# Cross-attention and a quantised FFN on one core per batch: the last two units of attention cut by query tile, the first tile's FFN begun inside the last one

## The chip, the cores and the metric

One Trainium2 chip, all eight cores. Each core computes one batch on its own; no data passes between cores. The metric is device time in microseconds (us) of the slowest core.

## The reference

For one batch: x is 256 queries x 256, ctx is 1601 keys x 128, 16 heads of width 128.

```python
xl = (x - mean) / sqrt(var + eps)
q, k, v = xl @ Wq, ctx @ Wk, ctx @ Wv            # 16 heads of 128
q, k = rmsnorm(q) * gq, rmsnorm(k) * gk          # over each head's 128
x = x + (softmax(q k^T / sqrt(128)) v) @ Wo
h = bitlinear158(layernorm(x), w1, b1)           # 256 -> 1024
h = layer_norm(gelu(silu(h)), ln_g, ln_b)
x = x + bitlinear158(h, w2, b2)                  # 1024 -> 256
# bitlinear158: rows rms-normed and rounded to 8 bits by their largest value,
# weights rounded to -1, 0, 1 by their mean absolute value
```

## The kernel before

Keys are never projected into K for the scores: each head's normalised query goes through Wk turned (`through_wk`), so that all heads score against the context itself; the K projection (`("k", t, g)` jobs) is made only for its norms, whose inverse roots `rk` are the scale of the exponential. Likewise V and Wo are multiplied into one matrix per head (`wv_wo`). fp32 values are split into two bf16 parts, and `product` makes one fp32-like product of three bf16 matmuls (lines 1129 to 1131).

**Units and steps.** Attention runs in 8 units of 2 heads x 256 queries, 512 columns each. A unit walks over 13 key tiles of 128 keys (the last has 65): 104 steps, n = 13u + t. A step has on TensorE `scores(n)` (three matmuls) and `weighted(n)`, which adds the weighted context to bank 4: three bf16 matmuls, or one fp32 matmul (L1283, two records) for the tiles in `f32_tiles`; on ScalarE two exponentials of 256 columns (L527), since each head has its own scale column; on VectorE the low part of the exponentials (`p_lower`, L679, left out for fp32 tiles) and the running sum (`add_up`, L857).

**Order.** TensorE's loop takes in iteration n: `scores(n+3)`, the jobs of `AT[n]`, `weighted(n)`. `scores(n+3)` waits for exponential n-1 (a ring of four banks). ScalarE and VectorE take the readers of the jobs of `AT[n]` three iterations later, in their own iteration n+3, after exponential n+3 (ScalarE), or between `p_lower(n+3)` and `add_up(n+3)` (VectorE). Every engine works strictly in its own order. Jobs: `q`, `k` (projections), `turn` (query transposed), `wk` (through Wk), `wvo`, `den` (sums of the exponentials), `out` (a unit's output through V Wo, added to x by `take_out`, L881). ScalarE copies bank 4 after a unit (`copy_o`) in iteration 13u+15, and from iteration 80 on it rounds the FFN's weights in eight pieces of 1024 columns, one at each even iteration (`ternary`, L557 and L560).

**Start.** The q projection's squares are summed on ScalarE, VectorE turns them into inverse roots (`q_scales`), scales the first two heads, and then prepares the product of the norm weights gq and gk (`scales_and_guard`, 128 partitions); `turn`, `k`, `wk` jobs follow.

**End.** After the last unit both query tiles go through the FFN, step by step interleaved: norm and rounding (`ffn_front`), scale (`ffn_scale1`), up projection, bias, silu by tanh, gelu with its table load, layer norm, rounding, down projection, `ffn_out` and the store.

## Time and profile before

| | us |
|---|---|
| median of 3 runs (271.28 to 272.88) | 271.87 |
| the profiled execution | 271.38 |
| span of its slowest core, number 3 (the cores span 266.1 to 269.5) | 269.5 |
| TensorE busy in that span | 241.9 (90%) |
| VectorE busy | 224.9 (83%) |
| ScalarE busy | 216.7 (80%) |
| GpSimd busy | 11.0 (4%) |

A busy TensorE is not one at its peak: matmul records overlap by part of their length, so what a matmul costs is the distance from its start to the next one's. The same holds for ScalarE and VectorE records that follow each other without a wait. The profiled execution lasts 1.9 us longer than the span of its slowest core.

### The profile page before, as it was taken

To read this page: it belongs to the slowest core of one execution; us is meant where nothing else is said; L and a number is where in the kernel's file an instruction comes from. 1 tells how busy PE (TensorE), PEld (TensorE's weight loads), DVE (VectorE), ACT (ScalarE), POOL (GpSimd) and SP (SyncE) were. 2 spreads that over 40 slices of the span, in tenths; PEclk is the share of its full clock that TensorE was granted. 3 is DMA by queue.
4 is the path that set the end of the run, shared out by engine and by line. 5 is a ranking of instruction groups with operands and counts; after the bars stand their busy time and mean duration, and the time that the engine had idled before them with its cause. 6 is when DMAs were issued, how large, how long until landed. Compare 5 with 4: busy or idle time off the path is not lost.

```text
span 269.5 us, 4297 instructions; the slowest of 8 cores (266.1 to 269.5 us)
## 1 busy us (share of the span) xinstructions
PE 241.9 (90%) x1200; PEld 116.6 (43%) x1200; DVE 224.9 (83%) x511; ACT 216.7 (80%) x755; POOL 11.0 (4%) x21
## 2 busy tenths in 40 slices
PE   8495999998999999999899999999999999948183
PEld 3132444453455444544464445545555445423031
DVE  2339759999899768699798799999998989898995
ACT  0485799999978899899968968889799996537663
POOL 2210600000000000000000000000000000000300
PEclk9886899999999999999999999999999999997688
DMA  6899950000000000000000001920000000000001
GB/s 128 256 273 339 326 171 0 1 2 0 0 5 0 0 0 1 2 0 2 2 0 0 2 1 22 365 84 0 0 4 0 1 0 2 0 0 0 1 2 39
DMA packets 5893, 13.71 MB, mean 51 GB/s; under 512 B 429, under 2 KB 2926, under 8 KB 5358
## 3 DMA queue, kind: packets, MB, share of 16 engines
q1 hardware_dynamic: 5582, 13.31, 15.9%
q8 instruction: 10, 0.16, 0.2%
q10 hardware_dynamic: 288, 0.13, 0.2%
q14 instruction: 13, 0.11, 0.1%
HBM read 13.17 MB, written 0.26 MB: 50 GB/s over the span
## 4 chain that ended last, share of the span: by engine, by line
PE 57%; DVE 16%; ACT 14%; issue 7%; DMA 3%; POOL 1%; DVEq 0%; SPq 0%; ACTq 0%; POOLq 0%
PE bank L1129 17%; PE bank L1131 16%; PE bank L1130 16%; ACT squares_out L471 8%; ACT p_f L527 4%; DMA wq_all<-in_Wq 3%; DVE acc L857 3%; PE bank L1283 2%; DVE p_lo L679 2%; PE bank L1172 1%; PE bank L1209 1%; DVE p_f L959 1%; PE bank L1169 1%; PE bank L1168 1%; DVE p_f L985 1%
## 5 line engine op out<-in xcount | busy, mean ns | idle before, releaser
L527 ACT ACTIVATE p_f<-bank,guard,rk 128x256 f32<-128x256 f32 (+1 forms) x208 | 109.1, 600 | 17.8 <-PE bank L1131 16.8
L679 DVE TENSOR_TENSOR p_lo<-p_f 128x512 bf16<-128x512 f32 (+1 forms) x97 | 67.2, 695 | 16.9 <-ACT p_f L527 15.3
L471 ACT ACTIVATE squares_out<-bank 128x128 bf16<-128x128 f32 x224 | 61.0, 337 | 3.4 <-PE bank L1131 3.4
L857 DVE TENSOR_TENSOR acc<-acc,p_f 128x512 f32<-128x512 f32 (+1 forms) x88 | 60.1, 683 | 1.0
L471 ACT ACTIVATION_READ_ACCUMULATOR squares_out<-bank 128x1 f32 x224 | 54.7, 271 | 0.0
L1131 PE MATMUL bank<-qp_hi,cT_lo 128*128 128x512 bf16 (+1 forms) x104 | 39.3, 378 | 0.0
L1130 PE MATMUL bank<-qp_lo,cT_hi 128*128 128x512 bf16 (+1 forms) x104 | 39.3, 378 | 0.0
L1129 PE MATMUL bank<-qp_hi,cT_hi 128*128 128x512 bf16 (+1 forms) x104 | 39.2, 377 | 0.0
L1129 PE MATMUL bank<-p_f,c_hi 128*128 128x512 bf16 (+1 forms) x97 | 37.6, 388 | 0.7 <-ACT o_f L443 0.5
L1131 PE MATMUL bank<-p_f,c_lo 128*128 128x512 bf16 (+1 forms) x97 | 37.6, 387 | 0.0
L1130 PE MATMUL bank<-p_lo,c_hi 128*128 128x512 bf16 (+1 forms) x97 | 36.6, 377 | 0.0
L1129 PE MATMUL bank<-wk_f,cT_hi 128*128 128x512 bf16 x52 | 20.9, 402 | 5.2 <-issue 2.4
L1131 PE MATMUL bank<-wk_f,cT_lo 128*128 128x512 bf16 x52 | 20.9, 402 | 0.0
L1130 PE MATMUL bank<-wk_lo,cT_hi 128*128 128x512 bf16 x52 | 20.4, 392 | 0.0
L1130 PEld LDWEIGHTS bank<-qp_lo,cT_hi 128*128 128x128 bf16 (+1 forms) x104 | 10.1, 97 | 14.8 <-issue 2.3
L1331 PE MATMUL bank<-zeros,identb 128*128 128x512 bf16 x35 | 10.5, 458 | 6.4 <-DVEq L986 6.4
L1129 PEld LDWEIGHTS bank<-qp_hi,cT_hi 128*128 128x128 bf16 (+1 forms) x104 | 10.2, 98 | 13.3 <-issue 1.7
L1131 PEld LDWEIGHTS bank<-qp_hi,cT_lo 128*128 128x128 bf16 (+1 forms) x104 | 10.1, 97 | 12.3
L1131 PEld LDWEIGHTS bank<-p_f,c_lo 128*128 128x128 bf16 (+1 forms) x97 | 9.3, 96 | 12.6
L881 DVE SCALAR_TENSOR_TENSOR x_res<-bank,rec,x_res 128x256 f32<-128x256 f32 x32 | 13.9, 478 | 0.6 <-PE bank L1131 0.5
L1129 PEld LDWEIGHTS bank<-p_f,c_hi 128*128 128x128 bf16 (+1 forms) x97 | 9.4, 97 | 10.4 <-ACT o_f L443 1.4
L1130 PEld LDWEIGHTS bank<-p_lo,c_hi 128*128 128x128 bf16 (+1 forms) x97 | 9.4, 97 | 9.0 <-issue 0.3
(183 smaller groups left out, 346.4 us busy)
## 6 DMA issues: line engine op xcount, KB each, us to landing
wq_all<-in_Wq SPq DMA_DIRECT2D x4, 512.0 KB, 14.8
wo_f<-in_Wo SPq DMA_DIRECT2D x1, 2048.0 KB, 18.8
wk_f<-in_Wk SPq DMA_DIRECT2D x4, 256.0 KB, 10.7
wvT<-in_WvT SPq DMA_DIRECT2D x1, 1024.0 KB, 14.1
wq_all<-in_w1T SPq DMA_DIRECT2D x1, 1024.0 KB, 6.6
wq_all<-in_w2T SPq DMA_DIRECT2D x1, 1024.0 KB, 9.4
ctx_f<-in_ctx SPq DMA_DIRECT2D x1, 768.0 KB
wkT_f<-in_WkT SPq DMA_DIRECT2D x1, 768.0 KB, 13.3
```

The source lines that it names most:

```text
L471: ins = act.activation(squares_out[:, n % 2, h], src[:, h], ACT.Square, accum_out=sums[:, j:j + 1])
L527: e = act.activation(p_f[0:rows, t, q], bank[0:rows, s, q], ACT.Exp, scale=rk[0:rows, g, at + j:at + j + 1], bias=guard[0:rows, 1:2])
L679: dve.tensor_tensor(dst, src, hi, ALU.subtract).then_inc(made, 1)
L857: dve.tensor_tensor(acc[0:rows, u % 2, :], a, p_f[0:rows, t, :], ALU.add).then_inc(added, 1)
L881: ins = dve.scalar_tensor_tensor(out=x_res[:, c % QT, :], in0=bank[:, bank_at(i), j * DIM:(j + 1) * DIM], scalar=rec[:, u % 2, c:c + 1], i ...
L959: dve.scalar_tensor_tensor(out=f_b[:, t, cols], in0=f_b[:, t, cols], scalar=1.0, in1=f_a[:, t, cols], op0=ALU.add, op1=ALU.mult).then_inc( ...
L985: yield from link(dve.scalar_tensor_tensor(out=f_b[:, t, :], in0=f_b[:, t, :], scalar=f_z[:, col], in1=lnb_bc, op0=ALU.mult, op1=ALU.add))
L1129: pe.matmul(dst, a_hi, b_hi, start=start, stop=False)
L1130: pe.matmul(dst, a_hi, b_lo, start=False, stop=False)
L1131: return pe.matmul(dst, a_lo, b_hi, start=False, stop=stop)
L1283: last = pe.matmul(dst, ctx_f[0:rows, t, :], p_f[0:rows, t, :], start=start, stop=stop)
L1331: pe.matmul(bank[:, b, :], identb[:], zeros[:], start=True, stop=True)
```

## The change

The last two units, 6 and 7, no longer hold two heads of both query tiles but four heads (12 to 15) of one query tile each: unit 6 the first tile, unit 7 the second. With four heads there are four exponentials of 128 columns to a step instead of two of 256. The jobs of heads 14 and 15 (`turn` 7, `wk` 7) stand two iterations earlier, `wvo` 7 five iterations before unit 7. The first tile's x is complete after `out` 6, so `den` 6, `out` 6 come at iterations 91, 92 and 93 (before: 93, 95, 97), and behind them new jobs: `f` (turn the rounded first tile) in iteration 95, `up` in 96 and 97. VectorE runs `ffn_front(0)` and `ffn_scale1(0)` as filler from its iteration 96, five steps an iteration, `ffn_hidden_in(0, .)` in 99 and 100, silu in 102 and 103; ScalarE copies the turned tile in 98 and takes tanh in 100 and 101. Unit 7 has eight fp32 key tiles instead of two. The two additions of `take_out` in units 6 and 7 fall on the same tile and are chained. After the units only the second tile goes through norm, up projection and silu. The second bias is added on VectorE, not GpSimd; the second tile is rounded on VectorE, not ScalarE.

At the start, gq and gk are loaded as one row of one partition each, without waiting for x; their product and the guard are worked out on that row ahead of the jobs and spread to 128 partitions by two small matmuls (`spread_g`); a first Exp on ScalarE stands ahead of the jobs; the inverse roots of the first two heads are worked out as soon as their squares are there (`q_pair_scales`), the other two later.

```diff
+    BY_TILE = U - 2
...
-    BUSY = (8, 8, 14, 5)
+    BUSY = (14, 8, 14, 5)
...
-        AT[B - 6].append(("turn", 2 * g + 1, 0))
-        AT[B - 3].append(("wk", 2 * g + 1, 0))
+        by_tile = 2 * g >= BY_TILE
+        AT[B - (8 if by_tile else 6)].append(("turn", 2 * g + 1, 0))
+        AT[B - (5 if by_tile else 3)].append(("wk", 2 * g + 1, 0))
     for u in range(U):
-        AT[u * NT + (11 if u == 0 else 7 if u < 5 else 0)].append(("wvo", u, 0))
+        AT[LAST * NT - 5 if u == LAST else u * NT + (11 if u == 0 else 7 if u < 5 else 0)].append(("wvo", u, 0))
         if u:
-            AT[u * NT + 2].append(("den", u - 1, 0))
-            AT[u * NT + 4].append(("out", u - 1, 0))
-            AT[u * NT + 6].append(("out", u - 1, 1))
+            early = u == LAST
+            AT[u * NT + (0 if early else 2)].append(("den", u - 1, 0))
+            AT[u * NT + (1 if early else 4)].append(("out", u - 1, 0))
+            AT[u * NT + (2 if early else 6)].append(("out", u - 1, 1))
+    F_AT = LAST * NT + 4
+    AT[F_AT].append(("f", 0, 0))
+    AT[F_AT + 1].append(("up", 0, 0))
+    AT[F_AT + 2].append(("up", 0, 1))
...
-        return () if u < 5 else (3, 6, 9) if u == 5 else (4, 9)
+        return () if u < 5 else (3, 6, 9) if u == 5 else (4, 9) if u == 6 else (2, 3, 5, 6, 8, 9, 11, 12)
...
+        g_row, g_both = sb("g_row", [1, 2 * D]), sb("g_both", [P, 2])
+        g_most, g_guard = sb("g_most", [1, 1]), sb("g_guard", [1, 1])
+        g_col, guard = g_both[:, 0:1], g_both[:, 1:2]
...
-                if kind == "q":
-                    if g and t == 0:
+                if kind == "q" and g:
+                    if t == 0:
...
+                        if kind == "q" and g == 0 and j == 1:
+                            ins.then_inc(q_half_squared, 1)
+                            copy(qf[:, t, :], src).then_inc(q_copied, 1)
...
-                g, at = u // 2, 4 * t + u % 2 * 2
-                for j in range(2):
-                    q = slice(j * SQ, (j + 1) * SQ)
+                g, at, n = (u // 2, 4 * t + u % 2 * 2, 2) if u < BY_TILE else (G4 - 1, 4 * t, 4)
+                for j in range(n):
+                    q = slice(j * W // n, (j + 1) * W // n)
                     e = act.activation(p_f[0:rows, t, q], bank[0:rows, s, q], ACT.Exp,
-                                       scale=rk[0:rows, g, at + j:at + j + 1], bias=guard[0:rows, 1:2])
+                                       scale=rk[0:rows, g, at + j:at + j + 1], bias=guard[0:rows])
                 e.then_inc(expd, 1)
...
-            act.wait_ge(ld["x"], 16)
-            act.dma_start(g_rows[:, 0, :], gq.partition_broadcast(P)).then_inc(ld["g"], 16)
-            act.dma_start(g_rows[:, 1, :], gk.partition_broadcast(P)).then_inc(ld["g"], 16)
+            act.dma_start(g_row[0:1, 0:D], gq.partition_broadcast(1)).then_inc(ld["g"], 16)
+            act.dma_start(g_row[0:1, D:], gk.partition_broadcast(1)).then_inc(ld["g"], 16)
+            act.wait_ge(zeros_made, 1)
+            act.activation(warm[:], zeros[:, 0:1], ACT.Exp)
...
+                if n - LAG - F_AT in (2, 3):
+                    tanh(0, n - LAG - F_AT - 2)
...
-            act.activation(warm[:], guard[:, 1:2], ACT.Gelu)
-            quantise_second()
-            for t in range(QT):
-                q1_turned(t)
-            for c in range(FH):
-                tanh(0, c)
+            act.activation(warm[:], guard, ACT.Gelu)
             gelu(0)
+            variance(0)
+            q1_turned(1, TURN1_BANK)
             for c in range(FH):
                 tanh(1, c)
-            variance(0)
             gelu(1)
...
+            def q_pair_scales(p):
+                if p == 0:
+                    dve.wait_ge(q_half_squared, QT)
+                else:
+                    q_summed(0)
+                c = slice(2 * p, 2 * p + 2)
+                n2, r, n = (a.rearrange("p (t h) -> p t h", t=QT)[:, :, c] for a in (n2q[:, 0, :], rq[:, 0, :], nq[:]))
+                for t in range(QT):
+                    ins = dve.tensor_scalar(n2[:, t, :], n2[:, t, :], ROOT_ROOM / D, ln_v[:, t:t + 1], ALU.mult, ALU.add)
+                yield from link(ins)
+                yield from rsqrt(r, n2, n)
+                dve.sem_inc(rq_first if p == 0 else rq_made, 1)
...
-                    ins = dve.scalar_tensor_tensor(out=x_res[:, c % QT, :], in0=bank[:, bank_at(i), j * DIM:(j + 1) * DIM],
-                                                   scalar=rec[:, u % 2, c:c + 1], in1=x_res[:, c % QT, :], op0=ALU.mult, op1=ALU.add)
+                    t = c % QT if u < BY_TILE else u - BY_TILE
+                    ins = dve.scalar_tensor_tensor(out=x_res[:, t, :], in0=bank[:, bank_at(i), j * DIM:(j + 1) * DIM],
+                                                   scalar=rec[:, u % 2, c:c + 1], in1=x_res[:, t, :], op0=ALU.mult, op1=ALU.add)
+                    if u >= BY_TILE and j == 0:
+                        whole(link(ins))
...
+            whole(scales_and_guard())
             for i in range(len(BEFORE)):
                 do_job(i)
                 if JOBS[i] == ("x", QT - 1, 0):
                     cT_lower(0)
                     wk_lower0()
                 elif JOBS[i] == ("q", QT - 1, 0):
-                    whole(q_scales(0))
+                    g_taken()
+                    whole(q_pair_scales(0))
                     normalise_first()
-                    whole(scales_and_guard())
                 elif JOBS[i] == ("k", 1, 0):
                     cT_lower(1)
                 elif JOBS[i] == ("turn", 0, 0):
-                    early = k_scales(0, K_PART, 0)
+                    early = both(k_scales(0, K_PART, 0), q_pair_scales(1))
...
+                if n == F_AT + 1:
+                    fill = chain(fill, front_and_scale(0))
+                for _ in range(5 if n > F_AT else 3):
                     next(fill, None)
+                if n - LAG - F_AT in (4, 5):
+                    ffn_silu(0, n - LAG - F_AT - 4)
             whole(fill)
+            bias2(0)
             for i in range(i, len(JOBS)):
                 do_job(i)
-            whole(both(front_and_scale(0), front_and_scale(1)))
-            for t in range(QT):
-                for c in range(FH):
-                    ffn_hidden_in(t, c)
-                if t == 0:
-                    for c in range(FH):
-                        ffn_silu(0, c)
-            mean = ffn_mean(0)
-            next(mean)
-            ffn_silu(1, 0)
-            whole(mean)
-            ffn_silu(1, 1)
+            front = ffn_front(1)
+            for _ in range(4):
+                next(front)
+            whole(ffn_mean(0))
+            whole(front)
+            bias2(1)
+            whole(both(ffn_scale1(1), ffn_root(0)))
             whole(ffn_centre(0))
-            whole(both(ffn_root(0), ffn_mean(1)))
-            whole(both(ffn_y(0), ffn_centre(1)))
-            whole(both(ffn_root(1), ffn_scale2(0)))
-            last = ffn_y(1)
-            for _ in range(3):
-                next(last)
-            whole(both(last, ffn_scale2(1)))
+            for c in range(FH):
+                ffn_hidden_in(1, c, UP_BANK[c])
+            for c in range(FH):
+                ffn_silu(1, c)
+            y = ffn_y(0)
+            next(y)
+            whole(ffn_mean(1))
+            whole(ffn_centre(1))
+            whole(both(y, ffn_root(1)))
+            whole(both(ffn_y(1), ffn_scale2(0)))
+            whole(ffn_scale2(1))
...
+            def spread_g():
+                pe.wait_ge(g_halves, 2)
+                pe.wait_ge(consts, 1)
+                pe.matmul(bank[:, G_BANK, 0:1], g_row[0:1, 0:D], ones[0:1, 0:1], start=True, stop=True)
+                pe.matmul(bank[:, G_BANK, 1:2], ones[0:1, :], g_guard[:], start=True, stop=True).then_inc(g_spread, 1)
...
+                elif kind == "f":
+                    q1_turned(0, bank_at(i))
...
+                elif kind == "f":
+                    bank_free(i)
+                    ffn_turn1(0, bank_at(i))
+                elif kind == "up":
+                    ffn_up(0, bank_free(i), b)
...
+                dst, q_hi, q_lo = bank[0:rows, s, :], qp_hi[:, u % 3, :], qp_lo[:, u % 3, :]
+                if u >= BY_TILE:
+                    dst = dst.rearrange("p (c q) -> p c q", c=4)
+                    q_hi, q_lo = (a[:, 0:2, :].rearrange("p s (a t q) -> p (s a) t q", a=2, t=QT)[:, :, u - BY_TILE, :] for a in (qp_hi, qp_lo))
                 if n >= S_RING:
...
-                    pe.wait_ge(qp_lo_made, u + 1)
-                product(bank[0:rows, s, :], cT_hi[:, t * P:t * P + rows], cT_lo[:, t * P:t * P + rows],
-                        qp_hi[:, u % 3, :], qp_lo[:, u % 3, :]).then_inc(scored, 1)
+                    pe.wait_ge(qp_lo_made, u + 1 if u < BY_TILE else U)
+                product(dst, cT_hi[:, t * P:t * P + rows], cT_lo[:, t * P:t * P + rows], q_hi, q_lo).then_inc(scored, 1)
...
             pe.wait_ge(expd, STEPS)
             keep_busy(BUSY[0], BUSY_BANK[0])
-            for t in range(QT):
-                ffn_turn1(t)
-            for t in range(QT):
-                for c in range(FH):
-                    ffn_up(t, c)
+            ffn_turn1(1, TURN1_BANK)
+            for c in range(FH):
+                ffn_up(1, bank[:, UP_BANK[c], :], c)
```

## Rows read from the trace of the kernel before

**Rows 1.** Windows view, core 3: sixth and seventh unit, what follows, two start/end windows; busy us (x), then PEclk

```profile
192.80:214.01 21.21, 21.21 (x111) 10.63 (x109) 19.62 (x37) 20.21 (x35) 0.00 (x0) 1.00 0.01 2
214.01:235.12 21.11, 20.57 (x103) 9.74 (x101) 19.23 (x34) 15.87 (x31) 0.00 (x0) 1.00 0.00 1
235.12:269.50 34.38, 18.41 (x99) 8.61 (x99) 28.61 (x104) 19.57 (x36) 2.24 (x2) 0.83 0.02 8
...
20.00:30.00 10.00, 6.99 (x24) 3.09 (x25) 8.86 (x26) 5.59 (x29) 1.04 (x1) 0.66 1.00 342
...
240.00:250.00 10.00, 5.87 (x20) 2.14 (x20) 8.94 (x40) 6.53 (x13) 0.00 (x0) 0.83 0.00 0
```

**Rows 2.** Timeline, ScalarE, unit 6: start us, us, engine, line, operation

```profile
199.46 0.61 ACT L443 ACTIVATE wvo_hi<-bank 128x512 bf16<-128x512 f32 x1
199.94 1.05 ACT L527 ACTIVATE p_f<-bank,guard,rk 128x256 f32<-128x256 f32 x2
200.84 1.19 ACT L560 ACTIVATE wT<-wq_all,round_down 128x1024 bf16<-128x1024 f32 x1
201.88 1.98 ACT L527 ACTIVATE p_f<-bank,guard,rk 128x256 f32<-128x256 f32 x4
203.69 1.30 ACT L557 ACTIVATE wq_all<-wq_all,round_up,w_inv 128x1024 f32<-128x1024 f32 x1
204.82 2.03 ACT L527 ACTIVATE p_f<-bank,guard,rk 128x256 f32<-128x256 f32 x4
```

**Rows 3.** Source view of L471 and L464: ns min/median/max of the squares

```profile
L471 ACT ACTIVATE squares_out<-bank x224: 262/317/523, 13.9 to 167.0; 128x128 bf16<-128x128 f32 x112
...
L464 ACT ACTIVATE sq<-bank x4: 595/629/739, 18.3 to 31.0; 128x512 f32<-128x512 f32 x4
```

**Rows 4.** Timeline, TensorE, unit 7: an output job, an fp32 tile, scores, a bf16 tile

```profile
224.53 0.27 PE L1131 MATMUL bank<-wvo_hi,o_lo 128*128 128x256 bf16 x1
224.64 1.02 PE L1283 MATMUL bank<-p_f,ctx_f 128*128 128x512 f32 x2
225.50 0.38 PE L1129 MATMUL bank<-qp_hi,cT_hi 128*128 128x512 bf16 x1
...
226.15 0.39 PE L1129 MATMUL bank<-p_f,c_hi 128*128 128x512 bf16 x1
```

**Rows 5.** Timeline, VectorE, unit 6: its three recurring operations

```profile
208.54 0.69 DVE L857 TENSOR_TENSOR acc<-acc,p_f 128x512 f32<-128x512 f32 x1
209.14 0.87 DVE L881 SCALAR_TENSOR_TENSOR x_res<-bank,rec,x_res 128x256 f32<-128x256 f32 x2
209.92 0.69 DVE L857 TENSOR_TENSOR acc<-acc,p_f 128x512 f32<-128x512 f32 x1
```

**Rows 6.** Timeline after the units: norm, rounding, turning, copy

```profile
238.81 0.75 DVE L925 BATCH_NORM_STATS2 f_st<-x_res 128x6 f32<-128x256 f32 x2
...
242.13 0.29 DVE L917 TENSOR_SCALAR f_q<-xln 128x256 bf16<-128x256 f32 x1
...
242.48 0.29 PE L1293 MATMUL bank<-identb,f_q 128*128 128x128 bf16 x2 [3.24 <-DVE f_q L917]
...
242.84 0.86 ACT L443 ACTIVATE f_q1T<-bank 128x256 bf16<-128x256 bf16 x2
```

**Rows 7.** Timeline of the start: VectorE's chain, TensorE's wait, the first exponential

```profile
17.49 0.36 DVE L773 TENSOR_SCALAR n2q<-n2q,ln_v 128x4 f32<-128x4 f32 x2 [3.91 <-ACT squares_out L471]
...
20.50 0.29 DVE L699 TENSOR_TENSOR g_rows<-g_rows 128x128 f32<-128x128 f32 x1
...
22.03 0.68 DVE L755 TENSOR_REDUCE n2k<-sq 128x4 f32<-128x512 f32 x1
...
24.08 0.74 DVE L825 SCALAR_TENSOR_TENSOR qT_lo<-bank,g_col,qT_hi 128x512 bf16<-128x512 f32 x1
...
30.09 1.02 ACT L527 ACTIVATE p_f<-bank,guard,rk 128x256 f32<-128x256 f32 x2
```

**Rows 8.** Timeline of the end: VectorE

```profile
260.14 1.28 DVE L985 SCALAR_TENSOR_TENSOR p_f<-p_f,f_z,wk_f 128x1024 f32<-128x1024 f32 x1
```

More of the change, by code:

```diff
@@ L215, in xattn_ffn @@
         p_flat = p_f[:].rearrange("p t w -> p (t w)")
-        f_a, f_b, junk = (p_flat[:, i * QT * F:(i + 1) * QT * F].rearrange("p (t f) -> p t f", t=QT) for i in range(3))
+        junk = p_flat[:, 0:QT * F].rearrange("p (t f) -> p t f", t=QT)
+        f_a, f_b = (wq_all[:].rearrange("p (t e f) -> p t e f", t=QT, e=2)[:, :, e, :] for e in range(2))
         f_q2T = wk_lo[:].rearrange("p (t k q) -> p t k q", t=QT, k=FC)
@@ L311, in job_read @@
                     "wvo": lambda: (wvo_lo_made, a + 1), "den": lambda: (rec_made, a + 1),
-                    "out": lambda: (out_taken, 2 * a + b + 1), "weights": lambda: (w_meaned, 1)}[kind]()
-        TURN1_BANK = (0, 1)
-        UP_BANK = ((2, 3), (0, 1))
+                    "out": lambda: (out_taken, 2 * a + b + 1), "f": lambda: (f_q1T_made[0], 1),
+                    "up": lambda: (f_h_made[0], b + 1), "weights": lambda: (w_meaned, 1)}[kind]()
+        TURN1_BANK = 1
+        UP_BANK = (0, 1)
         TURN2_BANK = ((2, 3), (0, 1))
@@ L319, in xattn_ffn @@
         BUSY_BANK = (3, 7)
+        G_BANK = 7
         Q_CUT = (0, 5)
@@ L676, in whole, with both @@
                     pass
+            def both(a, b):
+                for _ in a:
+                    next(b, None)
+                    yield
+                yield from b
             def lower(dst, src, hi, made):
@@ L1043, in front_and_scale @@
                 yield from scale
-            def both(a, b):
-                for _ in a:
-                    next(b, None)
-                    yield
-                yield from b
             def adds_at(n):
@@ L1337, in _ @@
             for i in range(len(BEFORE)):
+                if i == G_BANK:
+                    pe.wait_ge(g_made, 1)
                 do_job(i)
+                if JOBS[i] == ("q", QT - 1, 0):
+                    spread_g()
             pe.wait_ge(consts, 2)
```

88 lines of the change are left out of this document (39 added, 49 removed).

## The prediction

> **What bounds the kernel now.** Read first the windows of the last two units and of what follows [rows 1]. Unit 6 lasts 21.2 us with TensorE busy throughout, ScalarE for 20.2 and VectorE for 19.6; unit 7 lasts 21.1 us with ScalarE busy for 15.9 only, because the weight rounding is over; then come 34.4 us in which VectorE is busy for 28.6. So there are two places to look at: two units in which ScalarE stands just behind TensorE, and a tail that hangs on VectorE. Then read ScalarE's timeline [rows 2] for what one more instruction costs it, TensorE's [rows 4] and VectorE's [rows 5] for the same, and the start [rows 7].
>
> The price of an instruction is the distance to the next start. ScalarE: two exponentials take 0.90 (199.94 to 200.84), four 1.81, so 0.45 each; a copy of 512 columns 0.48; a rounding piece 1.04 or 1.13 in turn [rows 2]. TensorE: a bf16 tile or the scores 0.65 (225.50 to 226.15), so 0.22 a matmul; an fp32 tile 0.86; an output matmul 0.11 [rows 4]. VectorE: 0.60 for 512 columns, 0.78 for the pair of x additions [rows 5].
>
> **1. Four exponentials of 128 columns for two of 256.** No row shows an exponential of 128 columns. Squares of 128 and of 512 columns last 262 and 595 ns at least [rows 3]: 0.87 ns a column, 0.11 us for 128. So an exponential of 128 columns should cost 0.45 - 0.11 = 0.34 us, and a step 1.36 instead of 0.90. Bounds: 0.22 each (half of 0.45, a step as before) and 0.45 (no saving, a step of 1.81). I take 0.34, by the columns, since copies and rounding pieces fit the same line. The Trainium skill ("ScalarE: Activation LUTs", "What ACT_TABLE_LOAD costs") gives an ACTIVATE 186 ns + 0.833 a column, 93 for each pointer operand, and lets neighbours overlap by 93. By that page, as an estimate, 128 columns with a pointer scale and bias cost 0.39, a step 1.54; the trace has 0.45 for 256 columns where the page gives 0.49, so the rows are a little cheaper.
>
> ScalarE's ledger of unit 6: 13 x 1.36 = 17.7; copy of bank 4, wvo 6 and now wvo 7: 3 x 0.48 = 1.4; three pieces of each kind, 6.5. Sum 25.6 us against 21.2 now: **+4.4**. TensorE needs about 20 and VectorE less, so ScalarE is the bound and nothing hides this. Without the cover that ScalarE's idle 1 us gave, every piece counts.
>
> **2. turn 7 and wk 7 two iterations earlier.** Scores of unit 6 (issued in iteration 75) now need the low part of wk 7's result, which VectorE makes in its iteration 76, before: in 73. TensorE waits for a copy on ScalarE and one VectorE operation of 0.60 behind the exponential. I take **+0.7**, between 0 (ScalarE is ahead) and 1.5.
>
> **3. Unit 7.** Count from its first exponential, T = 0. ScalarE: five exponential steps 6.8, pieces 1.13 + 1.04, copy 0.48: exponential 95 ends at 9.5. TensorE has waited once meanwhile: out 6 in iteration 92 needs the copy that ScalarE makes in its iteration 93, some 3 us idle, which it has to spare as it runs ahead of ScalarE. Then VectorE, which does everything of its iterations 95 to 97 in order before the rounded tile is there: p_lower 95 (0.6), four additions to x, each pair chained, 2 x 0.9 = 1.8 (0.78 a pair unchained [rows 5]), add_up 95 to 97 (1.8), and the front of tile 0. Two fronts interleaved take 3.6 us from 238.81 to 242.42 [rows 6]; one alone lies between half of it and all of it; I take 2.6. Sum 6.8. Job f makes TensorE wait for that in iteration 95, ahead of weighted 95 and scores 99. From the rounding to the copied tile another 0.8 (242.42, copy from 242.84 for 0.4) [rows 6], overlapping weighted 95 (0.65), then scores 99 (0.65) and 0.2 to the exponential: exponential 99 starts some 8.5 us after 95 ended, at 18.0. ScalarE has only exponentials 96 to 98 and a copy to do, 4.4 us. So **4.2 us of stall** that neither ScalarE nor TensorE fills; queued behind the waiting transposes are weighted 95 and every later score, and ScalarE waits for these in its exponential 99. That the ring of scores is three deep is why it can't be passed.
>
> After it TensorE has scores 99 to 103 (5 x 0.65 = 3.3), up (4 x 0.22 = 0.9), six fp32 tiles (5.2) and two others (1.3): 10.7 us from 17.2, so bank 4 is complete at 27.9 and its copy starts at 28.1, against 21.1 now [rows 1]: **+7.0**. The six further fp32 tiles (0.21 each on TensorE) take 6 x 0.60 from VectorE, of which the front uses 2.6 and bias and silu 2.6.
>
> **4. The clock.** TensorE idled 3.24 us at 242.48 [rows 6], and the window 240 to 250 was granted 0.83, so 3.4 us at 1.2 GHz; after the waits of the start the window 20 to 30 was granted 0.66, 6.8 us [rows 1]. Idle times of about 3 and 4.4 us in unit 7 look like these. 3.4 us at half clock in a stretch that TensorE bounds cost **+1.7** (0 to 3.4).
>
> **5. The tail**, from the copy of bank 4. Before, tile 1's last scaling (L985) starts at 260.14 [rows 8], 25.0 after 235.12. After, on VectorE: x complete at 3.9 (before 3.7; silu of tile 0 and the chaining hold it by 0.2); front of tile 1 with the mean of tile 0 2.9; bias 0.3; ten pairs of small operations 2.2; centring 1.3; bias and silu of one tile 2.7; scaling 1.3; mean 0.4; centring 1.3; maximum, small ones and root 2.8. Sum 19.1. What follows is as before, 9.4, plus 1.0 because on ScalarE the second tile's squares now stand behind the first's rounding. 29.5 for 34.4 us: **-4.9** (-3 to -6.5). The fronts, biases and silus of one tile are what goes; two additions of a bias come from GpSimd.
>
> **6. The start.** The scale chain begins when two heads' squares are there, not four: it starts at 17.49 now [rows 7], four squares of 0.25 us earlier afterwards, -1.0. The g operations, 20.50 to 22.03 (1.5 us), go from between; they run at about 6 us, under the wait for Wq. turn_lower (24.08) then waits for ScalarE, which copies the turned queries when its squares of the K tiles are done, about 21.3, so it starts at about 22.1: -2.0, and somewhat more if TensorE, idling less, keeps its full clock. q_pair_scales(1) costs VectorE about 0.3. I take **-2.3** at the first exponential (30.09) and all that follows; bounds 0 (late weights of a full DMA queue eat it) and -4. Loading one row, the first Exp ahead of the jobs and spread_g are hidden by the wait for Wq and cost nothing on the path (0.3 us of matmuls if not).
>
> **Sum**: -2.3 + 0.7 + 4.4 + 7.0 + 1.7 - 4.9 = +6.6 us on the profiled 271.4 (span 269.5 and 1.9 around it): 278.0. The median shown is 0.5 above the profiled execution; I say **278.3**.
>
> **Rivals.**
> A. *The stall of job f doesn't form*, because the front is quicker or falls into gaps. Unit 7 is then ScalarE's sum: 17.7 + 2.2 + 0.5 + 0.3 + two tanh 1.0 and the last tile 1.0 = 22.7, +1.6 instead of +7.0, no clock loss: 271.5. For it: VectorE has idle time in unit 7 today. Against: the chain of 6.8 us stands in program order behind exponential 95.
> B. *Faster: short exponentials overlap*, 0.22 each. The place is L527 in 26 steps; it decides from about 0.25 each, where TensorE is the bound of unit 6 again. Item 1 and 2 go to 0; unit 7 keeps the stall, VectorE's 6.8 us behind an earlier exponential 95 (7.8): +5.1. -2.3 + 5.1 - 4.9 = -2.1: 269.7. For it: TensorE and VectorE operations of few columns do overlap their neighbours. Against: [rows 2], where the cost beyond the columns is 0.23 for 256 and no less for 1024.
> C. *tanh between exponentials changes the table twice*, four loads: about 283.5. In the trace tanh (L579) and gelu share one loaded table. The Trainium skill ("ScalarE: Activation LUTs", "Table sets: the hidden batching unit") puts tanh in exp's set as well; no row here shows that.
> D. In between: a shorter stall or a start that gives 3 to 4 us: 273.5 to 275.
> The change may also fail to shorten the start (DMA): 280.5, within the range of the first.
>
> **Chances.** The likeliest case 0.54, with its own range 275 to 282; A 0.15, B 0.12, C 0.04, D 0.15. A measurement tells about 0.5% (1.4 us). Faster than 270.5: B and a little of A, 0.14; within: most of A, 0.13; slower 0.73. The range takes A, D and the upper bounds in: 270.8 to 282.
>
> **What would show it.** Right: a step of four exponentials lasting 1.3 to 1.4 us; ScalarE without idle time in unit 6; a TensorE wait of 4 us or more released by L917 in unit 7 and a reduced clock behind it; copy of bank 4 to the end 29 to 30 us; first exponential at 27 to 28.5. Wrong: steps under 1.1 us; the first tile's rounding done before TensorE comes to job f; table loads among the exponentials.

## The result and the profile after

The changed kernel takes 278.12 us (median of 4 runs, 276.58 to 280.31); the kernel before took 271.57 us beside it. The ratio is 1.0257, 95% interval 1.0206 to 1.0308: slower by 2.6%. Some executions fall in a slower state (e5_two_fp32 has one of 308.76 us beside three of 282.65 to 285.88); the times and ratios here are of the others. The prediction said 278.3, and it named the right stages. But its terms are not all right: what one claimed too much, others claimed too little.

The profiled execution took 279.24 us, 1.1 above the median. From its page, the span, the busy times and the row of TensorE's clock in 40 slices:

```profile
span 277.4 us, 4356 instructions; the slowest of 8 cores (272.4 to 277.4 us)
...
PE 247.3 (89%) x1204; PEld 117.9 (43%) x1204; DVE 225.0 (81%) x519; ACT 227.0 (82%) x806; POOL 9.1 (3%) x19
...
PEclk9989999999999999999999999999999959999768
```

The page can't say where the time went: a busy TensorE of 89% hides two stages with other limits. The windows of core 2 (unit 6, unit 7, what follows; then one piece of the start and one of unit 7; columns as in [rows 1]) can:

```profile
191.86:217.65 25.79, 23.93 (x116) 11.14 (x114) 19.29 (x37) 25.79 (x62) 0.00 (x0) 1.00 0.00 1
217.65:246.56 28.91, 22.35 (x90) 9.99 (x90) 20.71 (x48) 23.12 (x60) 0.00 (x0) 0.88 0.00 1
246.56:277.40 30.84, 19.76 (x99) 9.08 (x99) 25.85 (x87) 16.77 (x31) 0.00 (x0) 0.81 0.03 9
...
20.00:30.00 10.00, 7.86 (x41) 3.56 (x39) 9.19 (x34) 8.35 (x44) 2.12 (x2) 1.00 1.01 322
...
220.00:230.00 10.00, 6.24 (x25) 3.20 (x26) 5.30 (x11) 8.36 (x21) 0.00 (x0) 0.66 0.01 2
```

Against [rows 1]: unit 6 was 21.2 us with TensorE busy throughout and is 25.8 with ScalarE busy throughout. Unit 7 was 21.1 and is 28.9, with no engine busy throughout: something waits on something. The end has become 3.6 us shorter. The half clock (1.2 GHz) that stood at 20 to 30 us has gone, and 6.8 us of it appear in unit 7.

All stages, in us, by the same four marks in each kernel's trace (first exponential, first of unit 6, first of unit 7, copy of bank 4). Each entry is the median of the eight cores, except the last column, which is the slowest core's span.

| kernel | to first exponential | units 0-5 | unit 6 | unit 7 | rest | slowest span |
|---|---|---|---|---|---|---|
| before | 28.0 | 162.6 | 21.2 | 21.1 | 34.5 | 269.5 |
| after | 24.3 | 164.0 | 25.8 | 28.9 | 30.4 | 277.4 |
| e1_start | 23.9 | 162.6 | 21.2 | 21.1 | 35.1 | 267.3 |
| e3_wide_exp | 24.0 | 164.0 | 21.1 | 27.3 | 30.2 | 268.9 |
| e7_pool_round | 23.9 | 164.0 | 22.8 | 27.2 | 30.6 | 274.7 |
| e4_f_late | 24.9 | 164.0 | 25.7 | 27.6 | 30.6 | 274.4 |
| e10_copy_early | 23.9 | 164.0 | 25.8 | 25.0 | 30.6 | 271.7 |
| e5_two_fp32 | 23.5 | 164.0 | 25.8 | 34.3 | 31.4 | 280.9 |
| e6_wk7_early | 24.8 | 164.8 | 25.8 | 28.9 or 31.3 | 30.8 | 278.9 |
| e8_start_pool | 23.8 | 162.6 | 22.0 | 20.7 | 35.3 | 266.0 |
| e11_repaired | 23.4 | 164.0 | 23.4 | 22.8 | 30.6 | 267.5 |
| e13_sums_later | 23.6 | 164.0 | 23.1 | 23.7 | 30.8 | 268.1 |

The slowest cores of the two profiles compared, stage by stage: -2.2 + 1.3 + 4.6 + 7.8 - 3.6 = +7.9 us, which is the difference of their spans (277.4 - 269.5) and of their times (279.24 - 271.38).

ScalarE's timeline after (start us, us, engine, line, operation; in brackets the idle time before and who ended it), first in unit 6, then through the hole of unit 7 to bank 4's copy:

```profile
191.86 4.30 ACT L536 ACTIVATE p_f<-bank,g_both,rk 128x128 f32<-128x128 f32 x12 [1.08 <-issue]
195.99 0.66 ACT L447 ACTIVATE o_f<-bank 128x512 f32<-128x512 f32 x1
...
224.74 1.39 ACT L569 ACTIVATE wT<-wq_all,round_down 128x1024 bf16<-128x1024 f32 x1
226.54 1.51 ACT L536 ACTIVATE p_f<-bank,g_both,rk 128x128 f32<-128x128 f32 x4 [0.41 <-PE bank L1162]
...
235.31 0.39 ACT L447 ACTIVATE f_q1T<-bank 128x256 bf16<-128x256 bf16 x1 [0.86 <-PE bank L1342]
236.62 1.51 ACT L536 ACTIVATE p_f<-bank,g_both,rk 128x128 f32<-128x128 f32 x4 [0.93 <-PE bank L1162]
239.94 0.64 ACT L580 ACTIVATE wq_all<-wq_all 128x512 f32<-128x512 f32 x1
246.56 0.66 ACT L447 ACTIVATE o_f<-bank 128x256 f32<-128x256 f32 x2 [1.27 <-PE bank L1332]
247.23 1.28 ACT L646 ACT_TABLE_LOAD   x1
```

Twelve exponentials take from 191.86 to 195.99: 0.34 each, 1.38 a step. The tanh at 239.94 stands between exponentials without a table load; the only load of this stretch comes at 247.23, for gelu. The waits of unit 7 (engine, line, awaited operation: us in total, times, longest):

```profile
PE bank L1160 <- ACT o_f L447: 4.3, 1, 4.3
ACT p_f L536 <- PE bank L1162: 3.7, 5, 1.2
PE bank L1342 <- DVE f_q L949: 2.1, 1, 2.1
```

TensorE waits twice: 4.3 us in iteration 92 for the copy of unit 6's bank, so that out 6 can start, and 2.1 us for the rounded tile of job f. TensorE's timeline behind the first wait, on which item 3 below rests (the second row begins the scores of step 95):

```profile
223.76 0.61 PE L1160 MATMUL bank<-p_f,c_hi 128*128 128x512 bf16 x1 [4.33 <-ACT o_f L447]
...
225.02 0.63 PE L1160 MATMUL bank<-qp_hi,cT_hi 128*128 128x512 bf16 x1
```

VectorE's timeline between the two waits, with the chain that job f waits for:

```profile
228.08 0.69 DVE L687 TENSOR_TENSOR p_lo<-p_f 128x512 bf16<-128x512 f32 x1 [2.25 <-ACT p_f L536]
228.69 1.00 DVE L909 SCALAR_TENSOR_TENSOR x_res<-bank,rec,x_res 128x256 f32<-128x256 f32 x2
...
231.72 0.42 DVE L957 BATCH_NORM_STATS2 f_st<-x_res 128x6 f32<-128x256 f32 x1
...
234.56 0.29 DVE L949 TENSOR_SCALAR f_q<-xln 128x256 bf16<-128x256 f32 x1
```

### The profile page after: what moved, and what is told of

It is laid out like the page before. It is cut to its first block, busy times and chain, and to the rows that moved or that the text cites. A ratio compares the mean times of both kernels' runs of the same rounds, so it can differ in the third digit from the quotient of the medians.

```text
span 277.4 us, 4356 instructions; the slowest of 8 cores (272.4 to 277.4 us)
## 1 busy us (share of the span) xinstructions
PE 247.3 (89%) x1204; PEld 117.9 (43%) x1204; DVE 225.0 (81%) x519; ACT 227.0 (82%) x806; POOL 9.1 (3%) x19
## 4 chain that ended last, share of the span: by engine, by line
PE 40%; ACT 27%; DVE 19%; issue 8%; DMA 3%; POOL 1%; DVEq 0%; SPq 0%; ACTq 0%; POOLq 0%
ACT p_f L536 13%; PE bank L1160 11%; PE bank L1162 10%; PE bank L1161 10%; ACT squares_out L475 8%; DVE acc L884 5%; DMA wq_all<-in_Wq 3%; PE bank L1380 2%; DVE p_lo L687 2%; DVE x_res L909 2%; PE bank L1203 1%; ACT wq_all L566 1%; PE bank L1200 1%; PE bank L1199 1%; DVE wq_all L1006 1%
## 5 line engine op out<-in xcount | busy, mean ns | idle before, releaser
L536 ACT ACTIVATE p_f<-bank,g_both,rk 128x256 f32<-128x256 f32 (+3 forms) x260 | 122.6, 588 | 18.9 <-PE bank L1162 17.4
L687 DVE TENSOR_TENSOR p_lo<-p_f 128x512 bf16<-128x512 f32 (+1 forms) x91 | 63.6, 700 | 23.7 <-ACT p_f L536 22.8
L1160 PE MATMUL bank<-p_f,c_hi 128*128 128x512 bf16 (+1 forms) x91 | 35.8, 393 | 6.5 <-ACT o_f L447 4.3
L1162 PE MATMUL bank<-p_f,c_lo 128*128 128x512 bf16 (+1 forms) x91 | 35.5, 390 | 0.0
L1161 PE MATMUL bank<-p_lo,c_hi 128*128 128x512 bf16 (+1 forms) x91 | 34.6, 380 | 0.0
L1160 PE MATMUL bank<-wk_f,cT_hi 128*128 128x512 bf16 x52 | 20.2, 389 | 3.0 <-DVE wvo_lo L687 1.3
L1162 PE MATMUL bank<-wk_f,cT_lo 128*128 128x512 bf16 x52 | 20.1, 386 | 0.0
L1161 PE MATMUL bank<-wk_lo,cT_hi 128*128 128x512 bf16 x52 | 19.6, 377 | 0.0
L1380 PE MATMUL bank<-zeros,identb 128*128 128x512 bf16 x41 | 13.8, 503 | 4.4 <-DVEq L1020 4.4
L1161 PEld LDWEIGHTS bank<-qp_lo,cT_hi 128*128 128x128 bf16 (+1 forms) x104 | 10.1, 97 | 15.1 <-issue 3.2
L1162 PEld LDWEIGHTS bank<-qp_hi,cT_lo 128*128 128x128 bf16 (+1 forms) x104 | 10.2, 98 | 12.5 <-issue 0.3
L1332 PE MATMUL bank<-p_f,ctx_f 128*128 128x512 f32 (+1 forms) x26 | 13.2, 595 | 0.0
```

The costliest lines, as they stand in the source:

```text
L536: e = act.activation(p_f[0:rows, t, q], bank[0:rows, s, q], ACT.Exp, scale=rk[0:rows, g, at + j:at + j + 1], bias=guard[0:rows])
L687: dve.tensor_tensor(dst, src, hi, ALU.subtract).then_inc(made, 1)
L1160: pe.matmul(dst, a_hi, b_hi, start=start, stop=False)
L1161: pe.matmul(dst, a_hi, b_lo, start=False, stop=False)
L1162: return pe.matmul(dst, a_lo, b_hi, start=False, stop=stop)
L1332: last = pe.matmul(dst, ctx_f[0:rows, t, :], p_f[0:rows, t, :], start=start, stop=stop)
```

## The experiments

All but the first and e8_start_pool are the changed kernel with the edit shown; the diffs show the lines that matter, not all of them. Each ratio is to the kernel before, run on the same chip.

**The start alone.** e1_start is the kernel before with the start's edits of the diff (one row of norm weights, spread_g, q_pair_scales) and nothing of the units or the tail.

```diff
-                    whole(q_scales(0))
+                    g_taken()
+                    whole(q_pair_scales(0))
```

> The kernel before with the start of the changed kernel alone (norm weights as one row, the first Exp early, inverse roots of the first two heads first); units and end as before. Theory: the first exponential comes 2.3 to 3.2 us earlier and nothing behind it changes, 268.4 to 269.3 us. Rival: the start gives less by itself, because units 0 to 5 wait for late weights or k jobs, 270.5 to 271.6 us.

269.06 us, ratio 0.9959 (0.9928 to 0.9991). The first exponential comes 4.1 us earlier on the median core, 2.7 on the slowest (30.1 to 27.4). The granted clock of 20 to 30 us is 1.00 on core 2 where [rows 1] has 0.66. Of the gain 1.1 to 1.8 us reach the time: the slowest core decides, it still has 3.4 us at half clock (12.5 to 15.9 on core 6), and the rest lasts 35.1 us on the median core instead of 34.5. Why the rest grew is open.

**Two exponentials of 256 columns in the last two units.** It leaves out the own scale factors of three of the four heads: two heads share one exponential and take one factor. The rest of the work is the same.

```diff
-                g, at, n = (u // 2, 4 * t + u % 2 * 2, 2) if u < BY_TILE else (G4 - 1, 4 * t, 4)
+                g, at, n = (u // 2, 4 * t + u % 2 * 2, 2) if u < BY_TILE else (G4 - 1, 4 * t, 2)
```

> The changed kernel with two exponentials of 256 columns to a step in units 6 and 7 too; each pair of heads is scaled with one head's factor, so the factors of the others are left out. Theory (ScalarE's instruction count bounds unit 6): unit 6 falls from 25.8 to 21.5 us, unit 7 from 28.9 to about 26.5, since job f still makes TensorE wait; 271 to 273 us in all. Rival (TensorE reading queries in four pieces, or VectorE, is the bound): unit 6 stays over 24 us, 276 or more.

271.64 us, ratio 1.0033 (1.0008 to 1.0059). Unit 6 is back at 21.1 us: all of its +4.6 is the two extra instructions a step. Unit 7 falls only from 28.9 to 27.3 on the median core (windows view, cores 0 and 1, the first begun 0.2 us too early):

```profile
211.10:238.70 27.60, 23.83 (x105) 11.12 (x106) 21.39 (x49) 16.94 (x33) 0.00 (x0) 0.94 0.00 1
```

```profile
208.90:234.70 25.80, 22.33 (x108) 10.60 (x106) 21.19 (x49) 16.77 (x34) 0.00 (x0) 1.00 0.00 1
```

Core 0 has 3.4 us at half clock, from 226.0, 14.7 us into the unit, and core 1 none; between the marks of the table they differ by 1.7 us (27.5 and 25.8).

**Rounding of the FFN weights on GpSimd.** ScalarE loses the scaling pieces, and keeps the others.

```diff
-                    act.activation(w, w, ACT.Identity, scale=w_inv[:, k // 2:k // 2 + 1], bias=round_up[:, 0:1]).then_inc(w_rounded, 1)
+            for k in range(4):      # GpSimd, after w_inverted
+                w = (w1_f, w2_f)[k // 2][:, k % 2 * F:(k % 2 + 1) * F]
+                pool.tensor_scalar(w, w, w_inv[:, k // 2:k // 2 + 1], ROUND, ALU.mult, ALU.add).then_inc(w_rounded, 1)
```

> The changed kernel with the four scaling pieces of the weight rounding on GpSimd instead of ScalarE; the four Sign pieces stay where they are. Theory (ScalarE without gaps in unit 6): unit 6 shortens by three pieces of 1.13 us, 25.8 to 22.4, unit 7 by 0 to 1.1; 273.5 to 275 us. Rival (GpSimd's access to memory slows VectorE, or its pieces come too late for Sign): unit 6 shortens by less than 1.5 us, 277 or more.

274.33 us, ratio 1.015 (1.0087 to 1.0214). Unit 6 lasts 22.8 us (-3.0), unit 7 27.2 (-1.7). So ScalarE's ledger is the bound of unit 6: with three pieces of 1.13 [rows 2] gone, 3.4 us, it shortens by 3.0. Three cores show what a piece at half clock costs; windows of unit 7 on cores 2, 1 and 4:

```profile
209.40:236.50 27.10, 21.57 (x97) 9.95 (x95) 20.53 (x47) 21.57 (x59) 0.00 (x0) 1.00 0.00 1
```

```profile
211.60:238.70 27.10, 23.23 (x97) 10.52 (x95) 20.53 (x47) 21.70 (x59) 0.00 (x0) 0.94 0.00 1
```

```profile
215.20:244.00 28.80, 23.33 (x97) 10.51 (x95) 20.44 (x47) 21.61 (x58) 0.00 (x0) 0.94 0.00 1
```

Core 2 has full clock. Core 1 has 3.4 us at half clock 5.7 us into the unit (217.3) and takes no longer. Core 4 has them 16.7 us in (231.9) and takes 1.7 longer. TensorE's timeline on core 4 has both waits of the unit, for the copy and for job f's tile:

```profile
220.09 0.40 PE L1163 MATMUL bank<-p_f,c_hi 128*128 128x512 bf16 x1 [1.89 <-ACT o_f L451]
...
230.78 0.27 PE L1345 MATMUL bank<-identb,f_q 128*128 128x128 bf16 x2 [3.57 <-DVE f_q L952]
```

Where ScalarE is less behind, the first is 1.9 us for 4.3 and the second 3.6 for 2.1. On this core, and two others, the clock falls behind the second; on three (core 1 among them) behind the first, on two not at all.

**Job f later.** The front of tile 0 begins where it did, and job f and up come in iterations 98 to 100 instead of 95 to 97.

```diff
-    F_AT = LAST * NT + 4
+    FRONT_AT = LAST * NT + 5
+    F_AT = LAST * NT + 7
...
-                if n == F_AT + 1:
+                if n == FRONT_AT:
...
-                for _ in range(5 if n > F_AT else 3):
+                for _ in range(5 if n >= FRONT_AT else 3):
```

> The changed kernel with the jobs f and up three iterations later (98, 99, 100), and with them the copy, tanh, bias and silu; the front of the first tile stays where it is. Theory (TensorE waits in job f for VectorE's rounded tile): the wait of 2.1 us and ScalarE's idle time behind it go, unit 7 falls from 28.9 to about 25.5 us, the tail grows by up to 1 us since silu falls into it, 275 to 276 us. Rival (unit 7 is TensorE's own work with eight fp32 tiles and the up projection): unit 7 stays over 28 us, 278.

276.25 us, ratio 1.021 (1.016 to 1.0259); unit 7 is 27.6, only 1.3 shorter where 3.4 were expected. The waits of its unit 7 (core 1):

```profile
PE bank L1161 <- ACT o_f L448: 4.3, 1, 4.3
...
ACT p_f L537 <- PE bank L1163: 3.6, 4, 1.7
```

The wait for f_q is gone from the list. TensorE's wait for the copy is untouched, and ScalarE's wait for scores has hardly changed: 3.6 us for 3.7.

**The copy of unit 6's bank one iteration earlier**, on top of e4: ScalarE makes it, and VectorE its low part, in iteration 92 rather than 93.

```diff
-                if n >= O_AT and (n - O_AT) % NT == 0:
-                    copy_o((n - O_AT) // NT)
+                for v in units_at(n):      # unit 6 at 92, the others as before
+                    copy_o(v)
```

> The kernel with f and up at 98 to 100, and in addition unit 6's bank copied and split one iteration earlier (92 for 93). Theory (TensorE's wait of 4.3 us for that copy in iteration 92 is not spare, as I had counted it, but part of the path of unit 7): the wait falls to 2.5 us or less and unit 7 from 27.6 to 25.5 to 26 us; 274 to 275 us. Rival (the wait is spare, ScalarE's own work sets unit 7): no change, 276.3.

273.53 us, ratio 1.012 (1.0094 to 1.0147). Unit 7 goes from 27.6 to 25.0 us. Its waits (core 6):

```profile
PE bank L1167 <- ACT o_f L454: 1.8, 1, 1.8
...
ACT p_f L543 <- PE bank L1169: 1.3, 2, 0.9
```

TensorE's wait shrank by 2.5 us (4.3 to 1.8) and the unit by 2.6. Part of it is the clock: on seven of e4's cores 6.8 us of unit 7 are at half clock, here 3.4 on every core. The one core of e4 that also had 3.4 took 26.9, so the wait itself is worth about 1.9. With job f out of the way, it is on the path.

**Two fp32 key tiles in unit 7 instead of eight.**

```diff
-        return () if u < 5 else (3, 6, 9) if u == 5 else (4, 9) if u == 6 else (2, 3, 5, 6, 8, 9, 11, 12)
+        return () if u < 5 else (3, 6, 9) if u == 5 else (4, 9)
```

> The changed kernel with the fp32 tiles of unit 7 as before (4 and 9). TensorE saves 6 x 0.21 = 1.3 us, VectorE gets 6 x 0.6 = 3.6 more, two of them ahead of the rounded tile. Theory (the path of unit 7 runs through VectorE's chain to job f, then through TensorE): about even, unit 7 28.5 to 30 us. Rival (TensorE's sum alone): 27.6.

283.84 us, ratio 1.0502 (1.0446 to 1.0557): unit 7 takes 34.3 us (32.9 to 35.0), 5.4 more, against both the theory and its rival. Its wait for the rounded tile (core 6):

```profile
PE bank L1342 <- DVE f_q L949: 4.3, 1, 4.3
```

The low parts of tiles 96 and 97 now stand in VectorE's queue ahead of the rounding of f's tile, and TensorE's wait for it doubles from 2.1 to 4.3 us. On top, every core but one shows another 6.8 us at half clock around it (the one 3.4). On core 6 the tile is rounded 8.5 us after the end of exponential 95, where the changed kernel takes 6.8, so 1.7 are the chain's; from there to exponential 99 another 1.9 more pass, in a stretch at half clock. The fp32 tiles cost TensorE 0.21 each [rows 4] and save this chain more than that: they belong to the change's good half. The rest of the 5.4 us wasn't taken apart.

**turn 7 and wk 7 two iterations earlier still**, to move them out of the way of unit 6's scores.

```diff
-        AT[B - (8 if by_tile else 6)].append(("turn", 2 * g + 1, 0))
-        AT[B - (5 if by_tile else 3)].append(("wk", 2 * g + 1, 0))
+        AT[B - (10 if by_tile else 6)].append(("turn", 2 * g + 1, 0))
+        AT[B - (7 if by_tile else 3)].append(("wk", 2 * g + 1, 0))
```

> The changed kernel with turn 7 and wk 7 two iterations earlier still (iterations 68 and 71). Theory (the 1.4 us by which the first exponential of unit 6 comes later after the first of all, 164.0 for 162.6 us, are the wait of the scores of unit 6 for wk 7): this stretch returns to 162.6 to 163.0, 277 us in all. Rival (it is the queries read in pieces or more work on ScalarE): it stays at 164.0.

279.57 us, ratio 1.0328 (1.0285 to 1.037). Units 0 to 5 take 164.8 us, not less but 0.8 more: in the stretch ahead of unit 6 (173 to 189 us, core 2) TensorE waits for VectorE's low part of the turned queries instead:

```profile
PE bank L1160 <- DVE qT_lo L852: 1.0, 1, 1.0
```

Unit 7 splits by core: 28.9 us on four, 31.3 on four. Windows of the last 15 us or so of it, core 0 of the slow four, then core 2:

```profile
230.80:247.60 16.80, 14.35 (x52) 6.11 (x50) 12.09 (x31) 10.68 (x30) 0.00 (x0) 0.81 0.00 0
```

```profile
228.30:242.70 14.40, 12.35 (x45) 5.25 (x44) 11.34 (x30) 11.09 (x31) 0.00 (x0) 1.00 0.00 1
```

The same work takes 2.4 us longer at a granted clock of 0.81. All cores run the same program and the counts of instructions are close; the clock is the difference that the profile shows.

**Start and GpSimd rounding on the kernel before.** e8_start_pool is e1_start with the GpSimd edit of e7_pool_round.

> The kernel before with the new start and with the scaling pieces of the weight rounding on GpSimd: units and end as before. Theory: the start's gain (269.1 us) and unit 6 nearer to TensorE's own sum, 20.3 for 21.2 us, together 268 us. Rival: unit 6 is TensorE's own already, 269.1.

268.43 us, ratio 0.9919 (0.9900 to 0.9938). Unit 6 is 0.8 longer, unit 7 0.4 shorter: as [rows 1] had TensorE as the bound of both, ScalarE's relief brought nothing in them. The median is below that of e1_start (0.9959), but the two intervals overlap at 0.993. In its profile no core has a piece at half clock before the first exponential, so its slowest core is there at 25.2 us, where e1_start's is at 27.4. Its median is the lowest of all kernels run, but its interval overlaps those of e1_start and e11_repaired.

**The repaired change.** e11_repaired takes e10_copy_early's two moves and the GpSimd rounding together, and puts ScalarE's second pieces in iterations 82, 84, 86 and 88.

> The kernel with the copy of unit 6's bank at iteration 92 and f and up at 98 to 100, and in addition the scaling pieces of the weight rounding on GpSimd and the four Sign pieces at 82, 84, 86 and 88. Theory: the gains add up, unit 6 25.8 to 23.9 us (three pieces of 1.13 less, one Sign piece more, GpSimd's slowing of VectorE some 0.4), unit 7 25.0 to 23.5 to 24; 270.5 to 271.5 us, no more than the kernel before. Rival (with ScalarE relieved another wait, the rounded tile or TensorE's own sum of 21.1 with idle 1.8, holds unit 7 at 25): 272 us.

269.58 us, ratio 0.9958 (0.9917 to 0.9999). Unit 6 23.4 us, unit 7 22.8, rest 30.6. The windows of unit 7 and TensorE's largest wait (core 0):

```profile
211.00:233.80 22.80, 20.71 (x99) 9.78 (x99) 20.99 (x49) 20.85 (x57) 0.00 (x0) 1.00 0.00 1
```

```profile
PE bank L1171 <- DVE p_lo L697: 1.8, 2, 1.0
```

Three engines are busy for about 21 of 22.8 us, the clock is full, and no wait is above 1.0. Of unit 7's 28.9 us 3.9 went by order alone (e4, e10; part of them by the half clock that went with the waits), and 2.2 more when the two rounding pieces left ScalarE's queue there. So repaired, the change is no slower than the kernel before, but it isn't shown to be faster than the new start alone (e1_start, 0.9959).

**The weight sums later**, on top of e11, to ask whether their bunching costs the 1.4 us ahead of unit 6.

```diff
+    WEIGHTS_AT = 5 * NT + 12
```

> The kernel e11 with the four pieces of weight sums, their job and the rounding three iterations later (sums in ScalarE's iterations 73 to 76 for 70 to 73). Theory (the 1.4 us lost ahead of unit 6 come from turn 7 and wk 7 falling on ScalarE among the weight sums): the stretch from the first exponential to that of unit 6 falls from 164.0 to 163 us or less, unit 6 and 7 stay within 0.5 us; 268.5 to 269 us. Rival (the scores of unit 6 wait for wk 7 whatever ScalarE has to do): 164.0 or more, 269.6.

271.41 us, ratio 1.0005 (0.9964 to 1.0046). Units 0 to 5 are 164.0 as before the edit: the sums are not the cause. Unit 7 is 0.9 longer, which wasn't looked into.

## Why the prediction was right, and where it was not

Each item in the prediction's own numbering, slowest core against slowest core.

**1. Short exponentials.** Forecast 0.34 each, unit 6 25.6 us; measured 0.34 and 25.8. Right, shown by the timeline, by ScalarE's 25.79 busy of 25.79, and by e3_wide_exp, where unit 6 falls to 21.1. The line through squares of 128 and 512 columns [rows 3] gave the cost of a shape that the trace did not have. The estimate of the Trainium skill ("ScalarE: Activation LUTs", "What ACT_TABLE_LOAD costs"), 0.39 and 1.54 a step, would have made unit 6 28 us (13 x 1.54 + 1.4 + 6.5): the measurement decides for the row. Rival B, exponentials that overlap, is excluded.

**2. turn 7 and wk 7.** Forecast +0.7, measured +1.3 (162.7 to 164.0). The bounds were 0 and 1.5; the value taken was half of what came. Neither later weight sums (e13) nor an earlier wk 7 (e6) took it away. The two timelines of TensorE ahead of unit 6 show where it lies. Before, wk 7's six matmuls stand behind the scores of step 78, the first of unit 6:

```profile
191.90 0.38 PE L1129 MATMUL bank<-qp_hi,cT_hi 128*128 128x512 bf16 x1
...
192.55 0.27 PE L1129 MATMUL bank<-qT_hi,wkT_f 128*128 128x256 bf16 x1
```

After, they stand ahead of them:

```profile
184.11 0.27 PE L1160 MATMUL bank<-wvo_hi,o_f 128*128 128x256 bf16 x1 [0.28 <-DVE x_res L909]
...
187.59 0.27 PE L1160 MATMUL bank<-qT_hi,wkT_f 128*128 128x256 bf16 x1
...
190.96 0.38 PE L1160 MATMUL bank<-qp_hi,cT_hi 128*128 128x512 bf16 x1 [0.16 <-DVE qp_lo L687]
```

Apart from the two waits TensorE has no idle time up to the scores of step 78, so the 0.65 us of these matmuls come on top ahead of unit 6, and unit 6, which ScalarE bounds, gives nothing back for them. By the distances between starts the wait for an addition to x costs 0.44 and that for wk 7's low part 0.41. Together 1.5, which is the size of the loss: counted from step 72, where the changed kernel is still 0.1 ahead, it is 1.4. The prediction had only waits in this term and took the work moved ahead of the mark at nothing. That is read from the traces; no kernel was run that removes one of the parts.

**3. Unit 7.** Forecast +7.0, measured +7.8, item 4's clock included. VectorE's chain came as worked out: 6.8 us forecast, 6.8 measured (228.08 to 234.85); from the end of exponential 95 (228.05) to the start of 99 (236.62) 8.6 for 8.5; from there to the copy of bank 4 9.9 for 10.1. In e7_pool_round, too, the copy comes 18.5 us after the end of exponential 95. All the 0.8 us lie ahead of it: exponential 95 ended 10.4 us into the unit, not 9.5. ScalarE would have been free for it at 225.8 (the piece at 224.74 and its 1.04 us) and began at 226.54, as it had to wait for the scores of step 95. TensorE took these up late, behind its wait of 4.3 us ("some 3 us idle" in the prediction), and at half clock: six matmuls from 223.76 to 226.30. At full clock they take 1.3 us [rows 4], and the scores would have been there at about 225.3, in time. This is an estimate from these rows, as no core kept its full clock there. By it the wait alone was to spare up to this place, as the prediction had said, and the half clock behind it was not foreseen there.

The late TensorE also reached job f late, and waited there 2.1 us and not the 4 or more that the prediction named as its sign; in e7_pool_round, with the first wait at 1.9, it is 3.6.

Rival A was wrong in itself: it said that without job f's stall the unit is ScalarE's sum, 22.7 us. With job f moved (e4) the unit takes 27.6, because TensorE, busy for some 23, also stands still for 4.3 and has a stretch at half clock. So the 4.2 us of stall were worth 1.3 alone, and here the first wait is not to spare: with the copy earlier too (e10) 25.0 are left, and 22.8 only in e11_repaired, where the two rounding pieces of unit 7 are somewhere else.

**4. The clock.** Forecast one piece of 3.4 us at half clock behind job f's wait, costing 1.7 (0 to 3.4). This is the step that missed: the half clock came behind the other wait, and twice as long, 221.1 to 228.0 on core 2, beginning inside TensorE's wait of 4.3 us: its matmuls of 512 columns stand 0.42 apart behind the wait, 0.22 from 227.99 on. It cost about the 0.8 us by which exponential 95 was late (item 3), and nothing behind that, where all took the forecast time. Core 6 with only 3.4 us (219.2 to 222.6) has the same 28.9; its scores of step 95 were at half clock too. Three cores whose 6.8 us begin 5 us into the unit, for 3 to 4 on the others, take 29.3 or 29.4. In e7_pool_round a piece early in the unit cost nothing and a late one 1.7; in e10_copy_early core 0 has one 19 us into the unit and takes 26.7 us for 25.0; in e3_wide_exp a late one cost 1.7. So the price of a piece where TensorE sets the pace was right, and the place wrong: behind job f it would have cost 1.7. Items 3 and 4 together were 8.7 forecast and 7.8 measured.

**5. The tail.** Forecast 29.5 us (-4.9), measured 30.8 on the slowest core (-3.6), 30.4 on the median one (-4.1). x is complete 4.2 after bank 4's copy (forecast 3.9). Two rows of VectorE's timeline after bound the chain:

```profile
250.77 0.43 DVE L957 BATCH_NORM_STATS2 f_st<-x_res 128x6 f32<-128x256 f32 x1
...
266.25 1.28 DVE L1019 SCALAR_TENSOR_TENSOR wq_all<-wq_all,f_z,wk_f 128x1024 f32<-128x1024 f32 x1
```

The last scaling starts 19.7 us after the copy (forecast 19.1), and 11.1 us follow it (forecast 10.4). Right in kind; 0.6 and 0.7 us too little in its two halves. The sum of single operations left nothing for the handing over between engines, which may be the reason; no experiment took the tail apart. The sign named for it, 29 to 30 us from the copy to the end, was missed by 0.8 on this core.

**6. The start.** Forecast -2.3, measured -2.2 at the first exponential of the slowest core (30.09 to 27.86), -3.7 on the median core. The scale chain, forecast at 16.5, starts at 17.21 (17.49 in [rows 7]), and turn_lower, forecast at 22.1, at 22.89 (24.08):

```profile
17.21 0.36 DVE L789 TENSOR_SCALAR n2q<-n2q,ln_v 128x2 f32<-128x2 f32 x2
...
22.89 0.74 DVE L852 SCALAR_TENSOR_TENSOR qT_lo<-bank,g_both,qT_hi 128x512 bf16<-128x512 f32 x1
```

The two steps came 0.7 and 0.8 later than was said. The rest came from what was only mentioned, the clock: 1.00 granted at 20 to 30 us instead of 0.66. From turn_lower to the first exponential 5.0 us pass where 6.0 did. The cores of the two traces bear it out: it is 5.0 on all eight after, none of which is at half clock there, and before 5.9 to 6.2 on the five that stay at half clock for 4.7 us or more behind turn_lower, 4.8 to 5.0 on the three that are back at full clock within 2.7. By e1_start the start alone, judged by the time, is worth 0.1 to 0.7%, less than its gain at the first exponential.

**Rival C**, table loads around tanh, is excluded by the trace: no load between the exponentials and the tanh at 239.94. "ScalarE: Activation LUTs" of the Trainium skill ("Table sets: the hidden batching unit") puts tanh in exp's set, and by that rule the trace agrees.

**The sum.** +6.6 forecast against +7.9 on the slowest cores: items 2, 3 and 5 were too kind to the change by 0.6, 0.8 and 1.3, items 1 and 6 by 0.2 and 0.1, and item 4, whose cost stands within item 3 as measured, was put 1.7 too high (6.6 + 3.0 - 1.7 = 7.9). 278.3 against 278.12 is closer than the steps deserve: its errors cancel, it compares a sum with a median, and the profiled execution lies 1.1 above that median. Right signs were the step of 1.38 us, unit 6 without idle time on ScalarE and the first exponential at 27.9; the wait of 4 us at job f, the reduced clock behind it and the length of the tail were not.

## What to carry to other kernels

Before a unit is split into more, shorter instructions, make the ledger of the engine that issues them: here steps grew from 0.90 to 1.38 us on an engine with 1 us to spare, and that alone was 4.6 us in unit 6. Work that is moved out of a unit bound by another engine saves nothing there and is paid where it lands. A wait may be called spare only for the order that it stands in: here it was hidden, by the estimate of item 3, while job f's stall came after it, and cost about 1.9 us once that was gone. Ask, too, what a drop of the clock behind the wait does to the work that is needed next. When two waits follow each other on one queue, test them together: here taking the second away was worth 1.3 us, both 3.9.
